# A scatter-add into the output rows becomes plain scatters and a sum at the end

### Which function is being tuned?

```python
# x: [B, S, D] after the second attention; h: what entered the block; 2976 = B*S rows
h2 = _ln(x, ln2_g, ln2_b).reshape(B * S, D)
wts, sel = jax.lax.top_k(h2 @ gate_w + gate_b, 2)
cw = (one_hot(sel, E) * softmax(wts)[..., None]).sum(axis=1)
res = zeros_like(h2)
for e in range(E):
    he = gelu(h2 @ w1[e] + b1[e])
    res = res + cw[:, e:e + 1] * (he @ w2[e] + b2[e])
return h + (x + res.reshape(B, S, D))
```

### What was edited?

The residual rows go to a tensor r_d of their own. The two expert rows of an output row get two places in a tensor y_d of 2 x 2976 rows: the destination that is written beside a row is now its row number plus 2976 times the choice. The scatter of the last stage writes there without adding, so that no two scatters write to the same row; GpSimd's wait for the scatter before, and its waits for the residual store and for the cleared pad rows, are gone, as is the clearing. SyncE's wait ahead of each load of xt stays. At the end four pieces of 124 partitions x 6 rows are loaded of r_d (ahead of the wait for the scatters) and of both halves of y_d (behind it), VectorE adds them in two additions of 124 x 1152 elements a piece, and four DMAs store the sums.

```diff
@@ -54,10 +54,11 @@
 W_COLS = 2 * FF + FF // 128 * D + D
 SPARE = NTILE - SLOTS // 128 + 1
 XS_ROWS = E * REGION + SPARE * 128
-ACC_ROWS = B * S + (E + SPARE) * 128
-
-
-LP = 96
+Y_ROWS = SLOTS + (E + SPARE) * 128
+
+
+LP, CJ = 124, 6
+NP_ = B * S // (LP * CJ)
 
 ROUTE = 28
 ROUTE_SEL = 17
@@ -167,8 +168,9 @@
     txt_d = dram("txt_d", [B * S_TXT, D])
     img_d = dram("img_d", [B * N_PATCH, D])
     ord_d = dram("ord_d", [B, S_TXT])
-    acc_d = dram("acc_d", [ACC_ROWS, D])
+    r_d = dram("r_d", [B * S, D])
     xs_d = dram("xs_d", [XS_ROWS, ROW])
+    y_d = dram("y_d", [Y_ROWS, D])
 
     ctx = ExitStack()
     with ctx:
@@ -320,6 +322,8 @@
         hidT = sb("hidT", [128, 2, FF])
         y_raw = sb("y_raw", [128, 2, D])
         y_row = sb("y_row", [128, 2, D])
+        last_r, last_ya = sb("last_r", [LP, NP_, CJ, D]), sb("last_ya", [LP, NP_, CJ, D])
+        last_yb = sb("last_yb", [LP, 2, CJ, D])
         experts_w = sb("experts_w", [128, E, W_COLS])
         moe_scope.close()
 
@@ -336,7 +340,8 @@
             tables_ready tails_stored0 tails_stored1 spare_stored zero_rows_ready attn_end moe_ones
             xt_loaded0 xt_loaded1 xt_loaded2 xt_loaded3 xT_done xT_ready up_done0 up_done1 w1_copied0 w1_copied1 w2_copied hid_ready0 hid_ready1
             down_done y_biased y_ready y_stored0 y_stored1
-            pads_cleared out_stored apart""".split()}
+            r_loaded0 r_loaded1 r_loaded2 r_loaded3 ya_loaded0 ya_loaded1 ya_loaded2 ya_loaded3 yb_loaded0 yb_loaded1
+            last_chain last_out out_stored apart""".split()}
         for e in range(E):
             s[f"expert_loaded{e}"] = sem(f"expert_loaded{e}")
         for k in range(4):
@@ -559,17 +564,13 @@
             for par in range(2):
                 sp.wait_ge(s[f"text_stored{par}"], 16 * (NT // 2))
 
-            sp.wait_ge(s["zero_rows_ready"], 1)
-            for first, count in ((B * S, E), (B * S + E * 128, SPARE)):
-                sp.dma_start(acc_d[first:first + count * 128, :].rearrange("(j p) w -> p j w", p=128), zero_rows[:, 0:count, 0:D]).then_inc(s["pads_cleared"], 16)
-
             def body(b):
                 if b.has_n:
                     load_h(b.i + 1)
                 if b.has_b:
                     g = b.i - 1
                     sp.wait_ge(s["r_ready"], (g + 1) * G)
-                    sp.dma_start(acc_d[0:B * S, :].rearrange("(b s) d -> s b d", s=S)[:, bass.ds(g * G, G), :], h_keep[0:S, :, :]).then_inc(s["r_stored"], 16)
+                    sp.dma_start(r_d.rearrange("(b s) d -> s b d", s=S)[:, bass.ds(g * G, G), :], h_keep[0:S, :, :]).then_inc(s["r_stored"], 16)
             attn_bodies(sp, body)
 
 
@@ -582,6 +583,9 @@
                     sp.dma_start(to, of).then_inc(s[f"expert_loaded{e}"], 16)
             for e in range(2):
                 load_expert(e)
+
+            def pieces(a, k):
+                return a.rearrange("(p j) d -> p j d", p=LP)[:, k * CJ:(k + 1) * CJ, :]
 
             sp.wait_ge(s["scattered"], 16 * TOPK * B)
             for k in range(2):
@@ -604,11 +608,20 @@
                 if isinstance(i, int) and 3 + 4 * i + p < E:
                     load_expert(3 + 4 * i + p)
             expert_steps(sp, load_ahead)
+            for k in range(NP_):
+                sp.dma_start(last_r[:, k], pieces(r_d, k)).then_inc(s[f"r_loaded{k}"], 16)
+
+
             sp.wait_ge(s["y_stored0"], 16 * (NTILE // 2))
             sp.wait_ge(s["y_stored1"], 16 * (NTILE // 2))
-            sp.dma_start(out.rearrange("b s d -> (b s) d").rearrange("(p j) d -> p (j d)", p=LP),
-                         acc_d[0:B * S, :].rearrange("(p j) d -> p (j d)", p=LP)).then_inc(s["out_stored"], 16)
-            sp.wait_ge(s["out_stored"], 16)
+            for k in range(NP_):
+                sp.dma_start(last_ya[:, k], pieces(y_d[0:B * S, :], k)).then_inc(s[f"ya_loaded{k}"], 16)
+                at_least(sp, s["last_out"], k - 1)
+                sp.dma_start(last_yb[:, k % 2], pieces(y_d[B * S:SLOTS, :], k)).then_inc(s[f"yb_loaded{k % 2}"], 16)
+            for k in range(NP_):
+                sp.wait_ge(s["last_out"], k + 1)
+                sp.dma_start(pieces(out.rearrange("b s d -> (b s) d"), k), last_ya[:, k]).then_inc(s["out_stored"], 16)
+            sp.wait_ge(s["out_stored"], 16 * NP_)
 
 
 
@@ -637,7 +650,7 @@
                              ident[0:N_PATCH, 0:N_PATCH].unsqueeze(1).broadcast_to([N_PATCH, 128 // N_PATCH, N_PATCH])).then_inc(s["img_sel_ready"], 1)
 
             link(pool.memset(zero_rows[:], 0.0))
-            link(pool.iota(zero_rows[:, :, D:D + 1].bitcast(I32), pattern=[[128, max(E, SPARE)], [0, 1]], base=B * S + E * 128, channel_multiplier=1))
+            link(pool.iota(zero_rows[:, :, D:D + 1].bitcast(I32), pattern=[[128, max(E, SPARE)], [0, 1]], base=SLOTS + E * 128, channel_multiplier=1))
             pool.dma_start(xs_d[E * REGION:XS_ROWS, :].rearrange("(j p) w -> p j w", p=128), zero_rows[:, 0:SPARE, :]).then_inc(s["spare_stored"], 16)
             link(pool.memset(ones_first[:], 1.0))
             link(pool.affine_select(out=ones_first[:], in_=ones_first[:], compare_op=ALU.is_ge, fill=0.0, base=S - 1,
@@ -652,7 +665,7 @@
 
 
             pool.wait_ge(s["spare_stored"], 16)
-            pool.iota(zero_rows[:, :, D:D + 1].bitcast(I32), pattern=[[128, max(E, SPARE)], [0, 1]], base=B * S, channel_multiplier=1).then_inc(s["zero_rows_ready"], 1)
+            pool.iota(zero_rows[:, :, D:D + 1].bitcast(I32), pattern=[[128, max(E, SPARE)], [0, 1]], base=SLOTS, channel_multiplier=1).then_inc(s["zero_rows_ready"], 1)
 
 
 
@@ -688,7 +701,7 @@
                                     pattern=[[0, SL]], channel_multiplier=-1))
             link(pool.memset(neg_half[:], -0.5))
             link(pool.iota(from_end[:], pattern=[[-1, E]], base=E, channel_multiplier=0, allow_small_or_imprecise_dtypes=True))
-            link(pool.iota(dest0[:], pattern=[[0, TOPK], [S, G]], base=0, channel_multiplier=1, allow_small_or_imprecise_dtypes=True))
+            link(pool.iota(dest0[:], pattern=[[B * S, TOPK], [S, G]], base=0, channel_multiplier=1, allow_small_or_imprecise_dtypes=True))
             link(pool.iota(tt_["t"][:], pattern=[[1, NTILE]], base=0, channel_multiplier=0, allow_small_or_imprecise_dtypes=True))
             link(pool.memset(runsum[:], 0.0))
             link(pool.tensor_copy(nT[HALF:HALF + 1, 1, :].bitcast(F32R).rearrange("p (a b) -> p a b", b=128),
@@ -780,12 +793,8 @@
                 if (at := xtile_at(i, p, 1)) is not None:
                     tile, place = at
                     wait_apart(pool, s["y_ready"], tile + 1)
-
-                    wait_apart(pool, s[f"y_stored{p % 2}"], half_count(i, p, 0) * 16)
-                    pool.indirect_dma_start(out=acc_d, out_offset=bass.IndirectOffsetOnAxis(ap=xt[:, place, D:D + 1].bitcast(I32), axis=0),
-                                            in_=y_row[:, place % 2, :], in_offset=None, compute_op=ALU.add).then_inc(s[f"y_stored{place % 2}"], 16)
-            pool.wait_ge(s["r_stored"], 16 * NG)
-            pool.wait_ge(s["pads_cleared"], 32)
+                    pool.indirect_dma_start(out=y_d, out_offset=bass.IndirectOffsetOnAxis(ap=xt[:, place, D:D + 1].bitcast(I32), axis=0),
+                                            in_=y_row[:, place % 2, :], in_offset=None).then_inc(s[f"y_stored{place % 2}"], 16)
             expert_steps(pool, scatter_rows)
 
 
@@ -1282,6 +1291,15 @@
             expert_steps(dve, expert)
 
 
+            for k in range(NP_):
+                dve.wait_ge(s[f"r_loaded{k}"], 16)
+                dve.wait_ge(s[f"ya_loaded{k}"], 16)
+                dve.tensor_tensor(last_ya[:, k], last_ya[:, k], last_r[:, k], ALU.add).then_inc(s["last_chain"], 1)
+                dve.wait_ge(s["last_chain"], k + 1)
+                dve.wait_ge(s[f"yb_loaded{k % 2}"], 16 * (k // 2 + 1))
+                dve.tensor_tensor(last_ya[:, k], last_ya[:, k], last_yb[:, k % 2], ALU.add).then_inc(s["last_out"], 1)
+
+
 
 
         @block.tensor
```

### What does the profiler show before the change?

How to read it: one execution, slowest core, us unless ns; L and a number is a source line. 1 busy time by engine, 2 the same in 40 slices (tenths; PEclk the granted TensorE clock), 3 DMA queues, 4 the chain that set the end, 5 groups by cost and what they waited for, 6 DMA issues and landing times.

```text
span 1333.4 us, 24154 instructions
## 1 busy us (share of the span) xinstructions
PE 1140.1 (86%) x7685; PEld 1021.3 (77%) x7685; DVE 747.5 (56%) x2065; ACT 517.8 (39%) x1099; POOL 509.5 (38%) x482
## 2 busy tenths in 40 slices
PE   1868999999999999999899999887816888898984
PEld 0656888987987887987787888775716888888884
DVE  4078264767566767566666556757343444444442
ACT  0234546454355454345345345532202333333331
POOL 5370024444435545424524523725430222222222
PEclk9979799999799998689899589997557999999998
DMA  9311200000000000000000000000038522222223
GB/s 178 73 37 43 72 1 9 2 10 18 10 10 16 13 10 19 8 8 12 15 7 13 16 0 10 19 2 15 13 89 196 127 36 36 36 33 36 36 36 90
DMA packets 68608, 47.01 MB, mean 35 GB/s; under 512 B 28863, under 2 KB 65236, under 8 KB 68485
## 3 DMA queue, kind: packets, MB, share of 16 engines
q1 hardware_dynamic: 42483, 30.71, 9.1%
q0 software_dynamic: 16208, 12.83, 6.4%
q10 hardware_dynamic: 9842, 2.57, 1.1%
HBM read 28.12 MB, written 20.15 MB: 36 GB/s over the span
## 4 chain that ended last, share of the span: by engine, by line
PE 27%; issue 19%; DMA 14%; POOL 12%; DVE 5%; DVEq 2%; SPq 1%; ACT 1%; POOLq 1%
DMA acc_d<-y_row,xt 7%; PE bank L1487 6%; POOL score L723 5%; DMA xt<-xs_d 4%; POOL xs_d L733 3%; PE bank L1474 3%; PE bank L1359 3%; PE bank L1507 3%; PE bank L1405 3%; PE bank L1396 2%; DMA acc_d<-h_keep 2%; POOL k2bd L749 2%; PE bank L1551 1%; PE bank L1539 1%; PE bank L1510 1%
## 5 line engine op out<-in xcount | busy, mean ns | idle before, releaser
L723 POOL TENSOR_TENSOR score<-score,smax 96x384 f32<-96x384 f32 x192 | 158.3, 826 | 200.8 <-DVE smax L1167 199.0
L785 POOL DMA_INDIRECT acc_d<-y_row,xt x54 | 85.4, 1581 | 239.5 <-DVE y_row L1281 209.9
L1487 PE MATMUL bank<-v,eT 96*96 96x65 f32 (+1 forms) x1536 | 171.8, 253 | 0.0
L1487 PEld LDWEIGHTS bank<-v,eT 96*96 96x96 f32 x1536 | 165.6, 184 | 0.9
L1539 PE MATMUL bank<-xT,w_now 96*128 96x128 f32 (+1 forms) x1296 | 156.4, 277 | 3.2 <-DVE w_now L473 1.8
L914 ACT COPY eT<-bank 96x384 f32<-96x384 f32 x192 | 91.0, 474 | 174.2 <-PE bank L1474 172.0
L1539 PEld LDWEIGHTS bank<-xT,w_now 96*128 96x128 f32 (+1 forms) x1296 | 154.6, 194 | 3.9 <-DVE xT L1258 3.9
L1474 PEld LDWEIGHTS bank<-ident,score 96*96 96x96 f32 x768 | 84.2, 137 | 68.6 <-ACT score L918 45.8
L1474 PE MATMUL bank<-ident,score 96*96 96x96 f32 x768 | 107.2, 267 | 24.9 <-ACT score L918 24.6
L1258 DVE TENSOR_SCALAR xT<-bank,g2col,b2col 96x128 f32<-96x128 f32 x108 | 39.1, 402 | 149.4 <-PE bank L1525 149.4
L943 ACT ACTIVATE hidT<-bank 128x384 f32<-128x384 f32 x108 | 52.6, 490 | 174.3 <-PE bank L1539 174.3
(11 more groups left out here) (237 smaller groups left out, 2147.7 us busy)
## 6 DMA issues: line engine op xcount, KB each, us to landing
experts_w<-in_L_ffn_w SPq DMA_DIRECT2D x16, 576.0 KB
xt<-xs_d SPq DMA_DIRECT2D x54, 97.0 KB, 1.9
acc_d<-h_keep SPq DMA_DIRECT2D x8, 279.0 KB
out<-acc_d SPq DMA_DIRECT2D x1, 2232.0 KB, 8.8
txt_d<-txt_h SPq DMA_DIRECT2D x22, 84.0 KB, 1.7
h_in<-txt_d SPq DMA_DIRECT2D x8, 231.0 KB
xpatch<-in_x ACTq DMA_DIRECT2D x16, 96.0 KB, 7.4
xs_d<-rows,posi POOLq DMA_INDIRECT x64, 4.2
```

What stands on the lines that cost most here:

```text
L723: pool.tensor_tensor(score[:, at], score[:, at], smax[:, at].unsqueeze(2).broadcast_to([SL, UH, SL]), ALU.subtract).then_inc(s["shifted"], 1)
L1487: ins = pe.matmul(z_bank[k % 2][0:SL, h * w:(h + 1) * w], eT[:, k % 2, h * SL:(h + 1) * SL], v[:, g, u * UH + h, :], start=True, stop=True)
```

### How long did it take before?

| | before |
|---|---|
| median of three runs | 1335.25 us |
| the profiled execution's own time | 1335.25 us |
| span of that execution in the profile | 1333.4 us |
| mean granted TensorE clock | 0.901 |
| TensorE busy over the span | 1140.1 us (86%) |
| VectorE, ScalarE, GpSimd busy | 747.5, 517.8, 509.5 us |
| scatters to acc_d: count, first start, last start | 54, at 1023.6 us, at 1320.5 us |
| one scatter to acc_d, from issue to landing, median | 3.5 us |
| the copy acc_d to output, start | 1324.2 us |
| idle of TensorE before the transposes of xt, put down to the load of xt | 57.5 us |

### Faster or slower?

Run time went up by 2.9%.

The changed kernel took 1375.97 us, the median of four runs (1373.43 to 1377.39). The ratio is 1.029 with a 95% interval of 1.022 to 1.035: slower by about 42 us.

A forecast was written before the change was run, and what follows sets the result against it. The prediction took the last stage to be bound by a two-tile loop through scatter-add and load of xt, not TensorE alone; -21 (loop) - 3 (last scatter) + 20 (end) = -4 us gave 1331 us, range 1313 to 1350.

The forecast's parts named there:

- The loop of two tiles: Last stage: a loop through transposes, down product, scatter-add and load of xt closes every two tiles, at 5.6 us a tile.
- 0.5 us from the landing: Last stage's scatter: without the read of the destination its landing was estimated to fall by 0.5 us for two tiles.
- 0.3 us from GpSimd's wait: Last stage's scatter: GpSimd's dropped wait was estimated to save 0.3 us for two tiles.
- 3 at the last scatter: End of the last stage: the last scatter no longer idles 2.70 us, entered in the sum as -3 us.
- The doubt that an indirect write without addition may take 4.2 us: Scatter's landing: dropping the addition is no proof of a quick landing, since the indirect write into xs_d takes 4.2 us.
- At the end 6.86 MB at about 250 GB/s: Kernel's end: y_d loads and output stores take 27 us plus some 4, 29 in all against 8.8, so +20 us.
- The loads of r_d lie under the last tiles: Before the kernel's end: loading the residual rows overlaps the last tiles; no time was added for it.
- The sum: Whole kernel: -21 for the loop, -3 for the last scatter, +20 for the end, together -4 us, within 2%.
- The strongest way to the slow side: Landing hardly falls, loop gives 5 us, tail at 196 GB/s costs 30: 1360 us; slower by over 2% had chance 0.05.

### Why was the prediction wrong?

The main cause of the measured outcome: the transfers between DRAM and SBUF that the change puts at the end have 124 partitions, and such a transfer ran on 4 of the 16 DMA engines. The profile after shows it, a busy share of 0.25 and 104 GB/s through 74 us, four packets at a time, 5.47 us for every piece of 558 KB. With the same transfers cut into 112 and 12 partitions the share was 0.92, the rate 264 GB/s, and the kernel took 1316.19 us in place of 1375.97, a little less than the kernel before (ratio 0.986, 0.973 to 0.999). Cut into 62 and 62 they ran on two engines (0.13, 52 GB/s), and it took 1450.89 us. With single transfers of 112 partitions, a tenth of the bytes left out, it took 1316.73 us at 283 GB/s.

The Trainium skill, page "DMA: Bandwidth & Descriptors", section "Why a DMA increments its semaphore by 16 and not by 1", states a rule for this: the number of engines is the largest one up to 16 that divides the slowest dimension of both sides. This case's traces agree for three sizes: 4 engines for 124 (share 0.25), 2 for 62 (0.13), and about all 16 for 112 (0.90). The same section says that on the queues of SyncE and ScalarE the lowest-numbered engines are taken; the two halves of 62 that shared one pair of engines, 10.95 us for both, agree.

Step by step:

- *The loop of two tiles is bound by the scatter's landing and the load behind it, not by TensorE alone, and the change shortens it.* Right. TensorE's idle time before the transposes, in the same 240 us (1020 to 1260), fell from 25.1 to 7.2 us. What is left stands almost all before 1063 us, in the first tiles; from 1200 us to the last tiles the chain of waits holds TensorE but for one gelu.
- *0.5 us from the landing and 0.3 us from GpSimd's wait, 21 us in all, and 3 at the last scatter.* Right way, too small. First to last scatter went from 296.9 to 265.1 us, 32 in place of 21. The landing, counted from the issue, fell by 1.2 us at the median (3.5 to 2.3), more than twice the estimate; half of that, 1.55 to 0.95 us, is GpSimd's own part. For 53 tiles, two to a turn of the loop, 26.5 x 1.2 gives 32 us too, but that sum doesn't show that the landing alone did it, since TensorE's own 4.85 us a tile are now the whole chain and cap the gain: 53 x (5.60 - 4.85) is 40 us, less the 7 us of idle time that are left. The dropped addition and the dropped wait of GpSimd went in one change, and no run parts them, so what each is worth stays open. With the new end left out the kernel took 1302.93 us, 38 less than before by the medians and 33 by their ratio of 0.975, where the prediction had 24. The doubt that an indirect write without addition may take 4.2 us, as into xs_d, didn't come true.
- *At the end 6.86 MB at about 250 GB/s and 4 us, less some of the last scatter's wait, make 29 us, in place of 8.8: +20.* This is the step that failed. The rate was taken from the closing copy and the weight loads, and it was assumed that a transfer of 124 partitions gets it. It got 104 GB/s: from the start of the last scatter to the end 80.3 us passed, where before it was 12.9, so +67 and not +20. At 104 GB/s the 6.86 MB alone take 66 us. That the step failed by the rate is shown by the run with 112 and 12 partitions. There the rate was 264 GB/s, and from the landing of the last scatter at 1280.0 to the end of the span 26.2 us passed, close to the 29 forecast.
- *The loads of r_d lie under the last tiles.* It missed too. Issued at 1266.55 us, they took until about 1293, while the first load of y_d is issued at 1284.08. That load was there only after 14.5 us, where a piece's 5.47 us and the 1.9 us that a load of xt takes to land would make 7.4, so they cost it an estimated 7 us. It is the same rate that failed here. They also hold up the last scatter: it landed after 5.69 us, and after 2.3 us in the run with 112 and 12 partitions.
- *The sum.* Forecast -21 - 3 + 20 = -4. In the profiled pair it was -32 + 67 = +35, and 42 by the medians. The strongest way to the slow side was named at 1360 us with a rate of 196 GB/s. It was the right term, but the rate was nearly twice what came, and its other half, a landing that hardly falls, did not come. The forecast also took the last scatter's wait of 2.70 us off twice, once as the 3 and in part again within the 29. With the rate repaired by the cut into 112 and 12 the kernel took 1316.19 us, less than the 1340.79 of the kernel before in the same comparison by 25 us, and by 19 going by their ratio, not by 4: the loop's saving, which was put too small, shows there.

What stays open: 17 of the 23 timed executions of the changed kernel lie between 1358.74 and 1377.39 us, and the profiled one is at the fast end of them. The traces place such differences ahead of the last stage, whose first scatter starts between 1013.2 and 1028.0 us in them. No run here was aimed at them.

### What carries over to other kernels?

Before a rate read from one transfer is given to another, compare the partitions of the two: here 112 gave 283 GB/s (264 with 12 more in a second transfer), 124 gave 104 and 62 gave 52. A busy share of the DMA engines that stands still at 0.25 or 0.13 under a queue that never empties points to few engines rather than to waits or bytes. And a loop that closes through a DMA is shortened by each part of that DMA, but only until the engine behind it has no idle time left, here at 4.85 us a tile.

### What did the runs show of the hardware?

The penalty is not softened by cutting: two transfers of 62 partitions, one behind the other, took 10.95 us where one of 124 took 5.47, since both went to the same two engines.

In the changed kernel, where the indirect DMA of 128 rows of 768 bytes neither adds nor waits for the one before, both its sides were shorter: GpSimd's part fell from 1551 to 954 ns and the time to landing from 3.5 to 2.3 us.

The copy from DRAM to DRAM took 8.8, 8.9 and 9.0 us from issue to landing with 96, 124 and 93 runs, although a load to SBUF with 124 partitions runs at less than half the rate of one with 112. All three were carried out as the same 64 packets, so the number of runs that the program writes did not reach the DMA engines when both sides were one unbroken stretch.
